# Two instructions moved in the group schedule of a two-block Swin kernel: ScalarE inverts the norms one place earlier, GpSimd prepares the input residual later

## The chip, the cores and the metric

The kernel runs on one core of a Trainium2 chip. The metric is device time in microseconds (us) of one execution; the number quoted is the median of three runs. Engines are named as in the profile: PE is TensorE (PEld its weight loads), DVE is VectorE, ACT is ScalarE, POOL is GpSimd, SP is SyncE, which here issues all DMAs.

## The reference

Two transformer blocks stand one behind the other on a float32 image tensor of 32 x 56 x 56 x 96. The first block ("swin") uses shifted 7x7 windows, 12 heads, cosine attention with a learned bias; the second ("plain") uses 8x8 windows and 6 heads. Only the first block is touched by the change. Its core, cut to what matters:

```python
xs = jnp.roll(x, (-3, -3), axis=(1, 2))            # then cut into 7x7 windows: xw
qkv = (xw @ qkv_w + qkv_b)                          # -> q, k, v, 12 heads of 8
denom = norm(q) * swapaxes(norm(k), -2, -1)
attn = einsum('whqd,whkd->whqk', q, k) / clip(denom, 1e-06) / clip(tau, 0.01)
attn = softmax(attn + bias + mask)
out = einsum('whqk,whkd->whqd', attn, v) @ proj_w + proj_b
x = shortcut + layernorm(out)                       # norm1, windows put back, rolled back
x = x + layernorm(gelu(x @ fc1_w + fc1_b) @ fc2_w + fc2_b)
```

## The kernel before, in words

The swin block is cut into 256 groups of 8 windows (one strip of 7 image rows, 4 pairs of windows; 8 groups make an image). All engines run the same kind of loop: a function `body(g, phase)` is a fixed list of steps, each with an offset d, so that step `f(d)` in body g works on group g + d. A group thus passes through the bodies as through a pipeline: its input is turned on PE in body g-2, queries, keys and values are made at the end of that body, norms and normalised keys come in body g-1, scores in body g, the mixing of values in body g+1, the projection and its layer norm in body g+2, the MLP in bodies g+3 to g+5. The order on each engine is written out by hand, and an engine takes its instructions strictly in that order. Engines meet by semaphores: `did[name]` counts how often a step was done, and `wait_ge(did[name], upto(group, ...))` holds the engine's own queue at that point.

The steps that matter here:

- `copy_turned` (L622 on ACT, L781 on DVE) copies exponentials that PE has turned (`turn_probs`, L484) out of the one PSUM bank psP. Each of a group's 4 pairs is turned in two parts; since there is one bank, `turn_probs` of a part waits until the part before it was copied (`did['probT']`). In PE's body the stretch in question reads `output(-4)`, `turn_probs(-1, 3, 0)`, `hidden(-3, 0)`, `turn_probs(-1, 3, 1)`, `hidden(-3, 1)`, `hidden(-3, 2)`, `turn_probs(0, 0, 0)`, `scores(0, 1)`. `hidden` is three matmuls (L448 to L450).
- `log_norms` and `invert_norms` (L666, L671 on ACT) take the logarithm of the squared norms of queries and keys and then exp(-0.5 x), both in place in `sq_norm`; the second waits for the first by a semaphore. `scale_k` and `scale_q` (L817, L823 on DVE) wait for the result and write `k_hat` and `q_hat`.
- `residual_x(1)` (L879 on POOL) adds a constant row to the input of group g+1 and puts the sum aside in `x_res`; that copy is used two bodies later. It reads `x_in`, of which there are two buffers, even and odd groups.
- `shift` (L873 on POOL) subtracts from the scores their greatest value `top`, which DVE finds in L738. `residual_x1` is L911, `epsilon_y` L885, which waits for DVE's L759, `result` L949.

SP runs one program of its own, in order. For each group number n it does three things: load the input of group n (L407), spread the keys of group n-2 over heads by 4 DMAs from `k_hat` to `k_heads` (L416), store the result of group n-8 (L411). A load has two waits, quoted here because they tie SP to POOL and PE:

```python
def may_load(n):
    sp.wait_ge(did['x_res'], upto(n - 2))
    sp.wait_ge(did['x_turned'], upto(n - 2))
```

So the load of group g+3 stands behind `residual_x(1)` of body g, and the spreading of group g+1 stands behind that load. PE's `scores(0, 0)` in body g+1 (L474) waits for the spreading (`did['k_spread']`). A load or a store is 3 DMAs for seven of the eight strips of an image. The last strip of an image (wy = 7) wraps around its lower edge because of the shift by 3 rows, and there `strip` issues 11 DMAs.

The plain block has 196 groups and a schedule of its own.

Of the kernel before, what the change touches and what calls it, by code (L numbers as in the profile page):

```python
# [96 lines left out]
def bcast(ap, axis, count):  # L97

    dims = [list(d) for d in ap.ap]
    dims.insert(axis, [0, count])  # L100
    return bass.AP(ap.tensor, ap.offset, dims)
# [19 lines left out]
def exists(group, groups):  # L121
    return not isinstance(group, int) or 0 <= group < groups
# [14 lines left out]
def swin_block(nc, cfg, src, dst, par, const, psum):  # L137
# [14 lines left out]
    with ctx:  # L152
# [5 lines left out]
        def upto(group, index=0, per=1):  # L158
            return count_for(group, index, per, groups)
# [232 lines left out]
        with nc.Block() as block:  # L392
# [43 lines left out]
            def moved(g, parity):  # L436
                return 0 if isinstance(g, int) and g < 0 else dma_total(parity, g // 2 + 1)
# [170 lines left out]
            def _(act):  # L608
                act.preload_act_table_set(EXP_SET)

                def body(g, phase):
# [4 lines left out]
                    def copy_turned(d, p, part):  # L616
                        if exists(g + d, groups):
                            act.wait_ge(did['prob_turned'], upto(g + d, 2 * p + part, 2 * PAIRS))
                            if part == 0:
                                act.wait_ge(did['mixed_made'], upto(g + d - 1, p // 2, 2))  # L620
                            to = probT[:, p, 3 * part:3 * part + 3, :].rearrange('p n q -> p (n q)')
                            nc.scalar.activation(to, psP[:, 0:3 * QT], ACT.Copy).then_inc(did['probT'], 1)  # L622

                    def exponentials(d, p):
                        if exists(g + d, groups):
                            act.wait_ge(did['shifted'], upto(g + d, p, PAIRS))
                            act.wait_ge(did['prob_turned'], upto(g + d - 1, 2 * p + 1, 2 * PAIRS))
                            nc.scalar.activation(prob[0:QT, p, :, 0:WIN], score[0:QT, p, :].rearrange('p (h k) -> p h k', k=WIN), ACT.Exp).then_inc(did['prob'], 1)  # L628
# [34 lines left out]
                    def log_norms(d):  # L663
                        if exists(g + d, groups):
                            act.wait_ge(did['sq_norm'], upto(g + d, 1, 2))
                            nc.scalar.activation(sq_norm[:, :, :], sq_norm[:, :, :], ACT.Ln).then_inc(did['log_norm'], 1)  # L666

                    def invert_norms(d):
                        if exists(g + d, groups):
                            act.wait_ge(did['log_norm'], upto(g + d))  # L670
                            nc.scalar.activation(sq_norm[:, :, :], sq_norm[:, :, :], ACT.Exp, scale=-0.5).then_inc(did['inv_norm'], 1)  # L671

                    def square_y(d, bank):
                        if exists(g + d, groups):
                            act.wait_ge(did['proj_made'], upto(g + d))
                            act.wait_ge(did['y_var'], upto(g + d - 1))
                            nc.scalar.activation(y_sq[:, :, :].rearrange('p n c -> p (n c)'), psM[0:TT, bank, 0:PAIRS * DIM], ACT.Square, scale=DIM ** (-0.5)).then_inc(did['y_sq'], 1)
# [24 lines left out]
                    high_x1(-3, B)  # L702
                    square_y(-2, A)
                    log_norms(1)
                    copy_turned(-1, 3, 0)
                    invert_norms(1)
                    exponentials(0, 1)
                    copy_turned(-1, 3, 1)
                    act.preload_act_table_set(GELU_SET)
# [6 lines left out]
                    invert_totals(-1, 1)  # L716
                    copy_turned(0, 1, 0)
                run_groups(act, groups, 56, body, 16)

            @block.vector  # L720
# [141 lines left out]
            def _(pool):  # L862

                def body(g, phase):

                    def parity(d):
                        return (phase + d) % 2

                    def shift(d, p):
                        if exists(g + d, groups):  # L870
                            pool.wait_ge(did['top'], upto(g + d, p, PAIRS))
                            view = score[0:QT, p, :].rearrange('p (h k) -> p h k', k=WIN)
                            nc.gpsimd.tensor_tensor(view, view, bcast(top[0:QT, p, :], 2, WIN), ALU.subtract).then_inc(did['shifted'], 1)  # L873

                    def residual_x(d):
                        if exists(g + d, groups):
                            pool.wait_ge(s_load[parity(d)], moved(g + d, parity(d)))
                            pool.wait_ge(did['x1'], upto(g + d - 4))
                            nc.gpsimd.tensor_tensor(x_res[:, (phase + d) % 4], x_in[:, parity(d)], bcast(res_row1[0:TT, :], 1, PAIRS), ALU.add).then_inc(did['x_res'], 1)  # L879

                    def epsilon_y(d):
                        if exists(g + d, groups):
                            pool.wait_ge(did['y_var'], upto(g + d))
                            pool.wait_ge(did['y_rstd'], upto(g + d - 1))
                            nc.gpsimd.tensor_tensor(y_eps[:, :], y_var[:, :], epsilon[:, :], ALU.add).then_inc(did['y_eps'], 1)  # L885

                    def rstd_y(d):
                        if exists(g + d, groups):
                            pool.wait_ge(did['y_eps'], upto(g + d))
                            pool.wait_ge(did['y_norm'], upto(g + d - 1))  # L890
                            nc.gpsimd.tensor_tensor(y_rstd[:, :], y_eps[:, :], half_power[:, :], ALU.pow).then_inc(did['y_rstd'], 1)
# [15 lines left out]
                    def residual_x1(d):  # L907
                        if exists(g + d, groups):
                            pool.wait_ge(did['x1'], upto(g + d))
                            pool.wait_ge(did['x2'], upto(g + d - 4))  # L910
                            nc.gpsimd.tensor_tensor(x1_res[:, (phase + d) % 4], x1[:, :, :], bcast(res_row2[0:TT, :], 1, PAIRS), ALU.add).then_inc(did['x1_res'], 1)  # L911
# [13 lines left out]
                    def epsilon_z(d):  # L925
                        if exists(g + d, groups):
                            pool.wait_ge(did['z_var'], upto(g + d))
                            pool.wait_ge(did['z_rstd'], upto(g + d - 1))
                            nc.gpsimd.tensor_tensor(z_eps[:, :], z_var[:, :], epsilon_sum[:, :], ALU.add).then_inc(did['z_eps'], 1)
# [18 lines left out]
                            pool.wait_ge(s_store[parity(d)], moved(g + d - 2, parity(d)))  # L948
                            nc.gpsimd.tensor_tensor(x2[:, parity(d)], z_ln[:, :, :], x1_res[:, (phase + d) % 4], ALU.add).then_inc(did['x2'], 1)  # L949

                    residual_x(1)
                    epsilon_z(-5)
                    rstd_z(-5)
                    norm_z(-5)
# [1 line left out]
                    shift(0, 0)  # L956
                    shift(0, 1)
                    residual_x1(-3)
                    epsilon_y(-2)
                    rstd_y(-2)  # L960
                    square_z(-4)
# [3 lines left out]
                    shift(0, 2)  # L965
                    shift(0, 3)
                run_groups(pool, groups, 56, body, 16)


# [716 lines left out]
```

## Time and profile before

| | |
|---|---|
| median of 3 runs | 7357.88 us (7355.99 to 7358.86) |
| time of the profiled execution | 7357.88 us |
| its span in the trace | 7355.7 us, mean granted TensorE clock 0.99 |
| PE busy | 7116.4 us (97%) |
| PEld busy | 5479.5 us (74%) |
| ACT busy | 6066.2 us (82%) |
| DVE busy | 5960.6 us (81%) |
| POOL busy | 5785.7 us (79%) |
| DMA | 214.37 MB, mean 29 GB/s |

The span is what the trace covers; the profiled execution took 2.2 us more than it. A matmul's record covers its way through the array and overlaps the next one's, so a busy PE is not a PE that could not have gone faster: gaps in its issue are seen better in the starts of the instructions and in the waits of PEld. The swin block fills roughly the first 4380 us of the span and the plain block the rest.

### The profile page before, as it was taken

To read this page: it belongs to the slowest core of one execution; us is meant where nothing else is said; L and a number is where in the kernel's file an instruction comes from. 1 tells how busy PE (TensorE), PEld (TensorE's weight loads), DVE (VectorE), ACT (ScalarE), POOL (GpSimd) and SP (SyncE) were. 2 spreads that over 40 slices of the span, in tenths; PEclk is the share of its full clock that TensorE was granted. 3 is DMA by queue.
4 is the path that set the end of the run, shared out by engine and by line. 5 is a ranking of instruction groups with operands and counts; after the bars stand their busy time and mean duration, and the time that the engine had idled before them with its cause. 6 is when DMAs were issued, how large, how long until landed. Compare 5 with 4: busy or idle time off the path is not lost. (4 is left out here: it accounts for less than half of the span.)

```text
span 7355.7 us, 316783 instructions
## 1 busy us (share of the span) xinstructions
PE 7116.4 (97%) x113246; PEld 5479.5 (74%) x113246; DVE 5960.6 (81%) x12718; ACT 6066.2 (82%) x11264; POOL 5785.7 (79%) x6469
## 2 busy tenths in 40 slices
PE   6999999999999999999999997999999999999999
PEld 4777777777777777777777775777777777777777
DVE  4898888888888888888888875777777777777776
ACT  4888888888888888888888876887887887887888
POOL 3899999899998999989999885666666666666665
PEclk9999999999999999999999998999999999999999
DMA  0111111111111111111111101111111111111111
GB/s 19 30 30 30 30 30 30 30 29 31 30 30 29 30 30 30 30 30 30 30 30 30 29 24 25 30 30 29 29 30 29 30 30 29 30 30 29 30 29 27
DMA packets 342621, 214.37 MB, mean 29 GB/s; under 512 B 265624, under 2 KB 341144, under 8 KB 341144
## 3 DMA queue, kind: packets, MB, share of 16 engines
q1 hardware_dynamic: 341146, 194.49, 10.9%
q8 instruction: 951, 15.58, 0.9%
q14 instruction: 524, 4.29, 0.2%
HBM read 78.66 MB, written 77.07 MB: 21 GB/s over the span
## 5 line engine op out<-in xcount | busy, mean ns | idle before, releaser
L873 POOL TENSOR_TENSOR swin_score<-swin_score,swin_top 113x588 f32<-113x588 f32 x1024 | 1178.8, 1171 | 72.2 <-DVE swin_top L738 68.8
L1561 POOL TENSOR_TENSOR plain_k_heads<-plain_k_hat,plain_head_mask 96x512 f32<-96x512 f32 x392 | 398.9, 1037 | 914.5 <-DVE plain_k_hat L1452 914.5
L484 PE MATMUL swin_ps_probs<-swin_ident,swin_prob 113*128 113x113 f32 x6144 | 1014.5, 274 | 62.1 <-ACT swin_probT L622 9.8
L622 ACT ACTIVATE swin_probT<-swin_ps_probs 128x339 f32<-128x339 f32 x1792 | 805.2, 449 | 303.2 <-PE swin_ps_probs L484 250.8
L484 PEld LDWEIGHTS swin_ps_probs<-swin_ident,swin_prob 113*128 113x128 f32 x6144 | 627.2, 141 | 496.9 <-ACT swin_probT L622 239.0
L733 DVE TENSOR_TENSOR swin_score<-swin_ps_scores,swin_bias_tab 113x588 f32<-113x588 f32 x1024 | 740.5, 765 | 71.6 <-PE swin_ps_scores L474 38.6
L738 DVE TENSOR_REDUCE swin_top<-swin_score 113x12 f32<-113x588 f32 x1024 | 730.3, 754 | 0.0
L628 ACT ACTIVATE swin_prob<-swin_score 113x588 f32<-113x588 f32 x1024 | 713.8, 697 | 0.1
L1439 DVE TENSOR_REDUCE plain_top<-plain_ps_scores 128x6 f32<-128x384 f32 x784 | 432.6, 552 | 277.2 <-PE plain_ps_scores L1214 277.2
L566 PE MATMUL swin_ps_dense<-swin_w_fc,swin_hid 128*98 128x96 f32 x6144 | 584.5, 252 | 1.4 <-ACT swin_hid L689 1.4
L1340 ACT ACTIVATE plain_probT<-plain_ps_probs 128x384 f32<-128x384 f32 x784 | 382.2, 488 | 225.6 <-PE plain_ps_probs L1238 225.4
L566 PEld LDWEIGHTS swin_ps_dense<-swin_w_fc,swin_hid 128*98 128x98 f32 x6144 | 555.5, 168 | 1.9 <-ACT swin_hid L689 1.7
L1279 PE MATMUL plain_ps_dense<-plain_w_fc,plain_hid 128*128 128x96 f32 x4704 | 552.3, 274 | 1.7 <-ACT plain_hid L1352 1.7
L1279 PEld LDWEIGHTS plain_ps_dense<-plain_w_fc,plain_hid 128*128 128x128 f32 x4704 | 540.7, 192 | 3.0 <-ACT plain_hid L1352 3.0
L1352 ACT ACTIVATE plain_hid<-plain_ps_dense,plain_b_fc 128x512 f32<-128x512 f32 x588 | 404.6, 688 | 149.8 <-PE plain_ps_dense L1191 131.9
L498 PEld LDWEIGHTS swin_ps_mixed<-swin_probT,swin_v_heads 128*32 128x32 f32 x24576 | 392.4, 110 | 151.9 <-issue 90.4
L474 PE MATMUL swin_ps_scores<-swin_k_heads,swin_q_hat 32*49 32x196 f32 (+1 forms) x12288 | 463.1, 337 | 14.0 <-issue 13.7
L498 PE MATMUL swin_ps_mixed<-swin_probT,swin_v_heads 128*32 128x49 f32 x24576 | 463.1, 209 | 0.6 <-issue 0.6
L1441 DVE TENSOR_TENSOR plain_score<-plain_ps_scores,plain_top 128x384 f32<-128x384 f32 x784 | 436.9, 557 | 27.0
L501 PE MATMUL swin_ps_mixed<-swin_probT,swin_sum_heads 128*32 128x196 f32 x6144 | 435.5, 330 | 0.0
L1346 ACT ACTIVATE plain_prob<-plain_score 128x384 f32<-128x384 f32 x784 | 404.1, 515 | 3.3 <-DVE plain_score L1441 3.3
L689 ACT ACTIVATE swin_hid<-swin_ps_dense,swin_b_fc 128x392 f32<-128x392 f32 x768 | 395.2, 585 | 7.6 <-PE swin_ps_dense L450 4.5
(189 smaller groups left out, 21291.4 us busy)
## 6 DMA issues: line engine op xcount, KB each, us to landing
swin_k_heads<-swin_k_hat SPq DMA_DIRECT2D x1024, 36.8 KB
plain_x_in<-between_blocks SPq DMA_DIRECT2D x784, 48.0 KB, 2.2
out_dram<-plain_x SPq DMA_DIRECT2D x784, 48.0 KB, 2.0
swin_x_in<-in_x SPq DMA_DIRECT2D x224, 136.5 KB
between_blocks<-swin_x SPq DMA_DIRECT2D x224, 136.5 KB
swin_x_in<-in_x SPq DMA_DIRECT2D x224, 19.5 KB
between_blocks<-swin_x SPq DMA_DIRECT2D x224, 19.5 KB
swin_x_in<-in_x SPq DMA_DIRECT2D x224, 2.6 KB
```

The source lines that it names most:

```text
L474: last = nc.tensor.matmul(psS[half * HALF:half * HALF + rows, band, p % 2 * BC:(p % 2 + 1) * BC], q_hat[part, parity(d), w * WIN:w * WIN + ...
L484: last = nc.tensor.transpose(psP[:, n * QT:(n + 1) * QT], prob[0:QT, p, 2 * hp:2 * hp + 2, :].rearrange('p h k -> p (h k)'), ident[0:QT, 0 ...
L498: nc.tensor.matmul(psO[32 * band:32 * band + 32, first:first + WIN], v_heads[:, (phase + d) % 4, 2 * p + half, band, n, :], probT[:, p, ba ...
L501: last = nc.tensor.matmul(psO[32 * band:32 * band + 32, SUMS:SUMS + 2 * TT], sum_heads[:, n, :], all_windows(probT[:, 2 * h:2 * h + 2, ban ...
L566: last = nc.tensor.matmul(psM[0:TT, bank, p * DIM:(p + 1) * DIM], hid[:, c, p * TT:(p + 1) * TT], w_fc2[:, c, :], start=c == 0, stop=c == ...
L622: nc.scalar.activation(to, psP[:, 0:3 * QT], ACT.Copy).then_inc(did['probT'], 1)
L628: nc.scalar.activation(prob[0:QT, p, :, 0:WIN], score[0:QT, p, :].rearrange('p (h k) -> p h k', k=WIN), ACT.Exp).then_inc(did['prob'], 1)
L733: nc.vector.tensor_tensor(score[0:QT, p, :].rearrange('p (b n) -> p b n', b=BANDS), psS[0:QT, :, p % 2 * BC:(p % 2 + 1) * BC], kind, ALU.a ...
L738: nc.vector.tensor_reduce(top[0:QT, p, :], score[0:QT, p, :].rearrange('p (h k) -> p h k', k=WIN), AX.X, ALU.max).then_inc(did['top'], 1)
L873: nc.gpsimd.tensor_tensor(view, view, bcast(top[0:QT, p, :], 2, WIN), ALU.subtract).then_inc(did['shifted'], 1)
L1279: last = nc.tensor.matmul(psM[0:TT, bank, p * DIM:(p + 1) * DIM], hid[:, c, p * TT:(p + 1) * TT], w_fc2[:, c, :], start=c == 0, stop=c == ...
L1441: nc.vector.tensor_tensor(shifted, from_psum, bcast(greatest, 3, WIN), ALU.subtract).then_inc(did['shifted'], 1)
```

## The change

Two steps change their place inside a body of the swin block; no instruction is added or taken away and no wait is changed.

```diff
@@ scalar engine, body(g, phase)
                     square_y(-2, A)
                     log_norms(1)
+                    invert_norms(1)
                     copy_turned(-1, 3, 0)
-                    invert_norms(1)
                     exponentials(0, 1)
                     copy_turned(-1, 3, 1)
@@ gpsimd engine, body(g, phase)
-                    residual_x(1)
                     epsilon_z(-5)
                     rstd_z(-5)
                     norm_z(-5)
...
                     shift(0, 0)
                     shift(0, 1)
                     residual_x1(-3)
+                    residual_x(1)
                     epsilon_y(-2)
                     rstd_y(-2)
                     square_z(-4)
```

On ACT, this is one piece of the difference in the row of instructions, in the steady part of the swin block. `swin_sq_norm` are the squared norms, `swin_probT` the copied part of the turned exponentials.

```order
 L677 ACTIVATE swin_y_sq<-swin_ps_dense 98x384
 L666 ACTIVATE swin_sq_norm<-swin_sq_norm 96x784
-L622 ACTIVATE swin_probT<-swin_ps_probs 128x339
-L671 ACTIVATE swin_sq_norm<-swin_sq_norm 96x784
+L671 ACTIVATE swin_sq_norm<-swin_sq_norm 96x784
+L622 ACTIVATE swin_probT<-swin_ps_probs 128x339
 L628 ACTIVATE swin_prob<-swin_score 113x12x49
 L622 ACTIVATE swin_probT<-swin_ps_probs 128x339
```

The copy of the first part of pair 3 (first L622) now stands behind both passes over the norms instead of between them.

On POOL, one body of the steady part before the change, from the last two `shift` steps of the body ahead on. `swin_x_res<-swin_x_in` (L879) is `residual_x`; `swin_x_res<-swin_x` (L911) is `residual_x1`, whose buffer number is left out of the name.

```order
L873 TENSOR_TENSOR swin_score<-swin_score,swin_top 113x588 x2
L879 TENSOR_TENSOR swin_x_res<-swin_x_in,swin_res_row 98x384
L929 TENSOR_TENSOR swin_z_eps<-swin_z_var,swin_epsilon_sum 98x4
L935 TENSOR_TENSOR swin_z_rstd<-swin_z_eps,swin_half_power 98x4
L942 TENSOR_TENSOR swin_z_ln<-swin_z_gain,swin_z_rstd 98x384
L949 TENSOR_TENSOR swin_x<-swin_z_ln,swin_x_res 98x384
L873 TENSOR_TENSOR swin_score<-swin_score,swin_top 113x588 x2
L911 TENSOR_TENSOR swin_x_res<-swin_x,swin_res_row 98x384
L885 TENSOR_TENSOR swin_y_eps<-swin_y_var,swin_epsilon 98x4
```

The same stretch of POOL with the change:

```order
L873 TENSOR_TENSOR swin_score<-swin_score,swin_top 113x588 x2
L929 TENSOR_TENSOR swin_z_eps<-swin_z_var,swin_epsilon_sum 98x4
L935 TENSOR_TENSOR swin_z_rstd<-swin_z_eps,swin_half_power 98x4
L942 TENSOR_TENSOR swin_z_ln<-swin_z_gain,swin_z_rstd 98x384
L949 TENSOR_TENSOR swin_x<-swin_z_ln,swin_x_res 98x384
L873 TENSOR_TENSOR swin_score<-swin_score,swin_top 113x588 x2
L911 TENSOR_TENSOR swin_x_res<-swin_x,swin_res_row 98x384
L879 TENSOR_TENSOR swin_x_res<-swin_x_in,swin_res_row 98x384
L885 TENSOR_TENSOR swin_y_eps<-swin_y_var,swin_epsilon 98x4
```

L879 went from ahead of L929 to behind L911, past seven instructions. The rows of PE, DVE and SP are the same before and after.

## Rows read from the trace of the kernel before

**Rows 1.** Windows: start:end, length, busy PE PEld DVE ACT POOL, PEclk, DMA share, GB/s.
```profile
184.00:4230.00 4046.00, 3990.14 (x68355) 3045.79 (x68354) 3602.67 (x6039) 3514.81 (x6521) 3677.92 (x3865) 1.00 0.12 30
```

**Rows 2.** Waits of PEld, window 1000 to 3500: total us, times, longest.
```profile
PEld swin_ps_probs L484 <- ACT swin_probT L622: 158.9, 447, 0.4
```

**Rows 3.** Timeline of ACT around the norms: start us, length us, instruction, idle before.
```profile
2025.35 0.86 ACT L666 ACTIVATE swin_sq_norm<-swin_sq_norm 96x784 f32<-96x784 f32 x1
2026.48 0.46 ACT L622 ACTIVATE swin_probT<-swin_ps_probs 128x339 f32<-128x339 f32 x1 [0.27 <-PE swin_ps_probs L484]
2026.83 0.84 ACT L671 ACTIVATE swin_sq_norm<-swin_sq_norm 96x784 f32<-96x784 f32 x1
2027.58 0.70 ACT L628 ACTIVATE swin_prob<-swin_score 113x588 f32<-113x588 f32 x1
```

**Rows 4.** Timeline of PE (last two passes of `hidden`) and of PEld (turns), same body.
```profile
2028.07 0.34 PE L449 MATMUL swin_ps_dense<-swin_x1T_low,swin_w_fc_high 96*128 96x392 f32 x1
2028.25 0.34 PE L450 MATMUL swin_ps_dense<-swin_x1T_high,swin_w_fc_low 96*128 96x392 f32 x1
...
2026.99 0.30 PEld L484 LDWEIGHTS swin_ps_probs<-swin_ident,swin_prob 113*128 113x128 f32 x3 [0.32 <-ACT swin_probT L622]
...
2028.65 0.30 PEld L484 LDWEIGHTS swin_ps_probs<-swin_ident,swin_prob 113*128 113x128 f32 x3 [0.39 <-ACT swin_probT L622]
```

**Rows 5.** Timeline of DVE: first search for the greatest score, and `scale_k`.
```profile
2020.60 0.76 DVE L738 TENSOR_REDUCE swin_top<-swin_score 113x12 f32<-113x588 f32 x1
...
2027.80 0.62 DVE L817 SCALAR_TENSOR_TENSOR swin_k_hat<-swin_qk,swin_inv_tau,swin_sq_norm 96x392 f32<-96x392 f32 x1 [0.73 <-ACT swin_sq_norm L671]
```

**Rows 6.** Timeline of POOL, one body.
```profile
2017.90 1.00 POOL L879 TENSOR_TENSOR swin_x_res<-swin_x_in,swin_res_row 98x384 f32<-98x384 f32 x1
...
2022.15 2.30 POOL L873 TENSOR_TENSOR swin_score<-swin_score,swin_top 113x588 f32<-113x588 f32 x2
2024.41 1.32 POOL L911 TENSOR_TENSOR swin_x_res<-swin_x,swin_res_row 98x384 f32<-98x384 f32 x1
2026.68 0.20 POOL L885 TENSOR_TENSOR swin_y_eps<-swin_y_var,swin_epsilon 98x4 f32<-98x4 f32 x1 [0.95 <-DVE swin_y_var L759]
```

**Rows 7.** Timeline of SP's queue: start us, length of the issues us, DMAs.
```profile
2019.09 1.95 SPq L407 DMA_DIRECT2D swin_x_in<-in_x  x3
2028.53 3.10 SPq L416 DMA_DIRECT2D swin_k_heads<-swin_k_hat  x4
...
2035.74 9.56 SPq L407 DMA_DIRECT2D swin_x_in<-in_x  x11
2045.43 3.09 SPq L416 DMA_DIRECT2D swin_k_heads<-swin_k_hat  x4
...
2168.89 8.81 SPq L407 DMA_DIRECT2D swin_x_in<-in_x  x11
```

**Rows 8.** Timeline of PE: where `scores(0, 0)` starts in two bodies.
```profile
2034.88 0.89 PE L474 MATMUL swin_ps_scores<-swin_k_heads,swin_q_hat 32*64 32x196 f32 x24
...
2051.53 0.89 PE L474 MATMUL swin_ps_scores<-swin_k_heads,swin_q_hat 32*64 32x196 f32 x24
```

**Rows 9.** Page, DMA issues: KB each, median us from issue to landing.
```profile
plain_x_in<-between_blocks SPq DMA_DIRECT2D x784, 48.0 KB, 2.2
```

**Rows 10.** Timelines of SP and PE where `scores` once waited for the spreading.
```profile
1578.34 3.10 SPq L416 DMA_DIRECT2D swin_k_heads<-swin_k_hat  x4
...
1584.93 0.90 PE L474 MATMUL swin_ps_scores<-swin_k_heads,swin_q_hat 32*64 32x196 f32 x24 [0.18 <-DMA swin_k_heads<-swin_k_hat]
```

**Rows 11.** Timeline of PE, `scores(0, 0)` in three bodies; its own loop jumps back in one.
```profile
1278.62 0.89 PE L474 MATMUL swin_ps_scores<-swin_k_heads,swin_q_hat 32*64 32x196 f32 x24
...
1299.23 1.58 PE L474 MATMUL swin_ps_scores<-swin_k_heads,swin_q_hat 32*64 32x196 f32 x24 [3.89 <-issue]
...
1317.88 0.89 PE L474 MATMUL swin_ps_scores<-swin_k_heads,swin_q_hat 32*64 32x196 f32 x24
```

**Rows 12.** Windows, as Rows 1, behind the next such jump.
```profile
2238.60:2242.00 3.40, 3.13 (x75) 2.29 (x78) 1.45 (x3) 0.41 (x1) 1.87 (x3) 0.50 0.18 49
```

## The prediction

> **What bounds the kernel now.** I read the windows first. Over the steady part of the swin block PE is busy 3990 of 4046 us [rows 1], no other engine above 91%: PE sets the period, or what holds PE up does. The starts of `scores(0, 0)` in neighbouring bodies give that period, 2051.53 - 2034.88 = 16.65 us [rows 8], and 256 groups pass through.
>
> Next the waits of PEld, since a matmul's record hides short gaps. In 2500 us PE's turns (L484) waited 447 times for ACT's copy L622, three times in each of about 149 periods [rows 2]. Two of the three stand where ACT's part of the change is: 0.32 us before the turn at 2026.99 and 0.39 us before the one at 2028.65 [rows 4]. So here PE and ACT hand one PSUM bank to and fro, and a late copy on ACT is a late PE.
>
> Last SP's queue and POOL. At a strip of the ordinary kind the load starts at 2019.09, and the spreading of keys at 2028.53: SP has nothing to do for over 7 us between [rows 7], as it waits for `k_hat`. At the last strip of an image 11 DMAs take 9.56 us, from 2035.74 to 2045.30, and the spreading follows 0.13 us behind. There the slack is used up already. Of the 32 such loads most take 8.81 us and 9.56 is a long one [rows 7]; I take 8.9.
>
> **ACT: the inverse of the norms ahead of the copy.** Before, the logarithm ends at 2025.35 + 0.86 = 2026.21, ACT is idle for 0.27 us until PE has turned, copies from 2026.48 to 2026.94, and PE goes on at 2026.99 [rows 3, 4], 0.05 us behind the copy. With the change the inverse stands ahead of the copy. It needs the logarithm, so it starts at about 2026.26 (0.05 us for a signal, the same distance) and runs 0.84 us, to 2027.10. The next ACT instruction starts 0.09 us before its end, as L628 does at 2027.58 behind L671 [rows 3]; the copy runs from 2027.01 to 2027.47 and PE's turn starts at 2027.52, 0.53 us late.
>
> Some of that comes back. PE starts its last pass of `hidden` at 2028.25; passes stand 0.18 us apart, so it could turn again at 2028.43, but starts at 2028.65 as the copy ahead isn't done [rows 4]. With the change that copy can start when the second turn is done: the turn at 2027.52 takes 0.5 us, the copy 0.46, so it is done by 2028.5, ahead of PE, which comes at 2028.43 + 0.53 = 2028.96. The 0.22 us stall is gone and 0.53 - 0.22 = 0.31 us stay. Behind it stand `scores(0, 1)`, on which DVE's next score reads hang, and DVE's copy, for which PE waits again; so I see nothing that would give the 0.31 back. 256 x 0.31 = 79 us. Bounds: 0.53 in full (136 us) if the stall at 2028.65 stays; below, a gain of the 0.22 (56 us) if the copy isn't delayed at all. I take 0.31, since each step of it has a row.
>
> What it buys: `scale_k` on DVE waited 0.73 us for the inverse [rows 5], and `k_hat` comes 0.57 us earlier (2026.26 against 2026.83). What waits for `k_hat` is SP, and `scores(0, 0)` behind it; the ordinary spreading ends its issue at 2031.63, PE comes at 2034.88 [rows 7, 8]. Nobody on the path is waiting there: worth nothing.
>
> **POOL: the residual behind residual_x1.** The instruction costs 1.00 us at either place. It leaves a place where POOL ran without a gap and comes to one where POOL idles for 0.95 us, ahead of L885 [rows 6]. The first `shift` can now start once `top` is there: 2020.60 + 0.76 + 0.06 = 2021.42 instead of 2022.15 [rows 5, 6], 0.73 us earlier. So `residual_x1` ends at 2025.73 - 0.73 = 2025.00 and `residual_x` at 2026.00, ahead of L885 at 2026.68. POOL's own work costs nothing; if that cover were gone, the wait of L885 would grow by at most the 1.00 us.
>
> What hangs on it is `x_res`: done at 2026.00 instead of 2018.90, 7.1 us later in each body, and SP's load waits for it. Queued behind that load on SP are the 4 spreading DMAs of the group that PE needs next, and then a store.
>
> In an ordinary group the load moves from 2019.09 to 2026.2 and takes 1.95 us [rows 7], to 2028.15; the spreading starts at about 2028.3, no later than the 2028.53 of before. Nothing lost; the load itself is turned a body later.
>
> In the last strip of an image the load starts at 2035.74 + 7.1 = 2042.8 and ends at 2051.7 (8.9 us). The spreading starts at 2051.9, its fourth DMA three quarters into the 3.09 us, at 2054.2 [rows 7]. Such small DMAs land 2.2 us after issue in the nearest row [rows 9]: 2056.4. PE comes to `scores(0, 0)` at 2051.53 + 0.31 = 2051.84 [rows 8] and waits 4.5 us. All engines hang on PE, so the delay is kept. The landing is the unknown: once PE started 3.5 us behind the end of the issues [rows 10], 2.0 us more than I take; that is the worst case.
>
> A stall of that kind costs more than its length. When PE's own loop jumps back it idles 3.89 us before `scores`. From 1278.62 over 1299.23 to 1317.88 two bodies take 39.26 us instead of 33.30: 5.96 us [rows 11], 2.0 more than the idle time. The reason is the granted clock: it is 0.50, the 1.2 GHz level, in the 3.40 us behind the next such jump [rows 12]. At half speed PE does half of 3.40 us of work in that time: 1.7 us on top, which I take.
>
> The Trainium skill has this in "TensorE: Matmul & The Clock Gate", Part 1, the HAM clock gate: an idle TensorE falls to half its clock and has to be busy for a while before it is let up. By that rule the clock drops at each of these stalls, and not at ACT's 0.31 us; without it the sum would be lower by 31 x 1.7 = 53 us. The trace agrees at the jumps; whether it does so behind a wait for a DMA no row here shows.
>
> So each such strip costs 4.5 + 1.7 = 6.2 us. There are 32; the first lies in the filling of the pipeline, where bodies are longer, and is left out. 31 x 6.2 = 192 us. Bounds of one: 5.3 (loads of 8.81, landing in 2.0, 1.4 for the clock) and 9.4 (load of 9.56, landing 2.0 later, 2.1 for the clock), so 164 to 291 us. At the next strip SP catches up: the 11-DMA store is issued by about 2064.5, the next `x_res` comes at about 2065.
>
> **Sum.** 79 + 192 = 271 us on a span of 7355.7: 7627, plus the 2.2 us around the span, 7629 us. The profiled execution took 7357.88, which is the median itself, so nothing is scaled. The plain block has none of the moved steps and stays.
>
> **The rivals.**
> 1. The clock isn't lowered behind these stalls. For it: the engine waits at another place than ahead of [rows 12]. Against: equal idle time. 7629 - 53 = 7576.
> 2. The spreading lands as late as there [rows 10], because it now stands right behind 11 load DMAs whose data share the DMA engines. Against: DMA share is 0.12 [rows 1]. 31 x 2.0 = 62 more: 7691.
> 3. ACT's delay stays in full, 0.53: the later turns meet copies that are late too. 56 more: 7685.
> 4. ACT's delay is taken back at a later wait of PE (the third of [rows 2], or the one for DVE). 79 less: 7550. Against: those copies wait for PE's own turns.
> 5. The long load is hidden (POOL comes to `residual_x` earlier than I reckon, or SP issues faster). Only ACT's part is left: 7437. Against: it would have to be 4.5 us.
> 6. The other side, at L817: the path that sets the period runs through the norms. Then 0.57 us earlier on ACT ends DVE's wait of 0.73, the scores follow and PE's 0.22 us stall goes: 7358 - 56 = 7302. It decides if PE's turn at 2026.99 isn't delayed, for which the inverse would have to fit into the 0.27 us that ACT is idle; it takes 0.84 [rows 3].
>
> **How the numbers follow.** Forecast 60%, its own range 7600 to 7660. Rivals 1 to 6: 8, 10, 8, 7, 4 and 3%. The time is the forecast's, 7629. For 8 in 10 the range takes in rivals 1 to 3, the bounds of the landing and the clock in part: 7560 to 7710. Only rival 6 isn't slower: faster by over 0.2% (about what a measurement of this kernel can tell from no change) 2%, within 0.2% 1%, slower 97%.
>
> **What the profile will show.** ACT: L671 starts 0.05 us behind L666, the copy L622 behind it without idle time, and PEld's turn waits about 0.8 us instead of 0.32; the wait of 0.39 us at the turn after it is gone. Period 16.95 us. DVE's wait before L817 is near nothing. POOL: L879 between L911 and L885, and a shorter wait of L885. SP: 11-DMA loads end about 7 us later, spreading right behind. PE: about 31 waits of 4 to 5 us at L474 for the spreading, each with a granted clock of 0.50 behind it. I am wrong on ACT if the period stays at 16.65, and on POOL if no such waits stand at L474.

## The result and the profile after

The change makes the kernel slower: 7623.82 us (median of 4 runs, 7623.17 to 7624.95) against 7356.93 us (4 runs), a ratio of 1.0363 with a 95% interval of 1.0344 to 1.0381. The forecast was 7629 us in a range of 7560 to 7710. The profiled execution took 7628.68 us, its span is 7626.5 us, 270.8 us more than before; 271 was the forecast for it. The time is lost in two places, as foreseen, but not in the shares foreseen.

First the longer period. Timeline of PE after, starts of `scores(0, 0)` in two neighbouring bodies and of `scores(0, 1)` between them; columns as in the rows ahead of the prediction (start us, length us, instruction, idle time before and what ended it):

```profile
2104.54 0.89 PE L474 MATMUL swin_ps_scores<-swin_k_heads,swin_q_hat 32*64 32x196 f32 x24
2115.62 0.89 PE L474 MATMUL swin_ps_scores<-swin_k_heads,swin_q_hat 32*64 32x196 f32 x24
2121.41 0.89 PE L474 MATMUL swin_ps_scores<-swin_k_heads,swin_q_hat 32*64 32x196 f32 x24
```

The period is 16.87 us where it was 16.65 [rows 8]. ACT, PE and PEld between them show why, to be read beside [rows 3, 4]:

```profile
2111.65 0.87 ACT L666 ACTIVATE swin_sq_norm<-swin_sq_norm 96x784 f32<-96x784 f32 x1
2112.55 0.86 ACT L671 ACTIVATE swin_sq_norm<-swin_sq_norm 96x784 f32<-96x784 f32 x1
2113.32 0.43 ACT L622 ACTIVATE swin_probT<-swin_ps_probs 128x339 f32<-128x339 f32 x1
2113.65 0.70 ACT L628 ACTIVATE swin_prob<-swin_score 113x588 f32<-113x588 f32 x1
...
2113.80 0.51 PE L484 MATMUL swin_ps_probs<-swin_ident,swin_prob 113*128 113x113 f32 x3 [0.48 <-ACT swin_probT L622]
...
2115.05 0.34 PE L450 MATMUL swin_ps_dense<-swin_x1T_high,swin_w_fc_low 96*128 96x392 f32 x1
2115.23 0.45 PE L484 MATMUL swin_ps_probs<-swin_ident,swin_prob 113*128 113x113 f32 x3
...
2113.80 0.30 PEld L484 LDWEIGHTS swin_ps_probs<-swin_ident,swin_prob 113*128 113x128 f32 x3 [0.81 <-ACT swin_probT L622]
```

The inverse L671 starts 0.03 us behind the logarithm, the copy L622 follows it with no idle time and ends at 2113.75, and PE's turn starts at 2113.80. PEld waited 0.81 us for it, 0.32 before. The turn after it, at 2115.23, follows the last pass of `hidden` by 0.18 us and has no wait left.

Then the last strip of an image. SP and PE around one of them:

```profile
1876.71 9.24 SPq L407 DMA_DIRECT2D swin_x_in<-in_x  x11
1886.08 3.10 SPq L416 DMA_DIRECT2D swin_k_heads<-swin_k_hat  x4
...
1868.77 0.89 PE L474 MATMUL swin_ps_scores<-swin_k_heads,swin_q_hat 32*64 32x196 f32 x24
...
1890.55 1.57 PE L474 MATMUL swin_ps_scores<-swin_k_heads,swin_q_hat 32*64 32x196 f32 x24 [4.84 <-DMA swin_k_heads<-swin_k_hat]
...
1910.39 0.89 PE L474 MATMUL swin_ps_scores<-swin_k_heads,swin_q_hat 32*64 32x196 f32 x24
```

The 11-DMA load is issued right up to 1885.95, the spreading comes 0.13 us behind it, and PE stands idle for 4.84 us until its data land. The windows (start:end, length, busy PE PEld DVE ACT POOL, PEclk, DMA share, GB/s) show the clock in the stall, behind it and after:

```profile
1886.10:1890.10 4.00, 0.00 (x0) 0.00 (x0) 0.48 (x1) 1.42 (x3) 2.32 (x3) 1.00 0.15 41
1890.10:1897.00 6.90, 6.45 (x90) 4.11 (x91) 2.80 (x5) 1.63 (x4) 2.58 (x3) 0.51 0.07 20
1897.00:1903.00 6.00, 5.51 (x53) 4.82 (x53) 4.38 (x9) 4.89 (x10) 2.59 (x4) 1.00 0.09 30
```

From 1890.10, 0.45 us before the stall ends, to 1897.00 PE is granted half its clock, 1.2 GHz; that stretch was 3.40 us in [rows 12]. The waits of PE over the swin block count most of these stalls, and SP's waits in the window 1000 to 3500 show what it waits for now (total us, times, longest):

```profile
PE swin_ps_scores L474 <- DMA swin_k_heads<-swin_k_hat: 129.8, 29, 5.8
...
SPq L407 <- POOL swin_x_res L879: 1109.2, 122, 13.2
```

By the starts of its instructions PE idles at L474 at all 32 last strips; at the first, which the forecast left out, for 2.56 us. The view puts most of these waits down to the spreading and a few to "issue".

And POOL, where `residual_x` has filled part of a gap that was there:

```profile
2107.74 2.30 POOL L873 TENSOR_TENSOR swin_score<-swin_score,swin_top 113x588 f32<-113x588 f32 x2 [0.19 <-DVE swin_top L738]
2110.00 1.00 POOL L911 TENSOR_TENSOR swin_x_res<-swin_x,swin_res_row 98x384 f32<-98x384 f32 x1
2110.96 1.33 POOL L879 TENSOR_TENSOR swin_x_res<-swin_x_in,swin_res_row 98x384 f32<-98x384 f32 x1
2112.99 0.20 POOL L885 TENSOR_TENSOR swin_y_eps<-swin_y_var,swin_epsilon 98x4 f32<-98x4 f32 x1 [0.70 <-DVE swin_y_var L759]
```

To put numbers on the stalls of a whole trace I took the starts of `scores(0, 0)` in groups 12 to 249, among which are 30 last strips. "Stall" is below how much longer than the median the body ahead of such a start took, "behind" the same for the body after it. With both edits the mean stall is 4.7 us (4.5 to 5.8) and the mean behind 2.3 (1.4 to 3.3), together 7.0 us. At all 30 there is a stretch of half clock, of 6.8 us at 25 of them. It begins before the stall is over, so that of its mean of 6.5 us only 4.8 lie behind the stall; half of 4.8 is 2.4, about what the body behind took longer.

### The profile page after: what moved, and what is told of

The parts are those of the page before. It is cut to its first block and busy times, and to the rows that moved or that the text cites. A ratio compares the mean times of both kernels' runs of the same rounds, so it can differ in the third digit from the quotient of the medians.

```text
span 7626.5 us, 316787 instructions
## 1 busy us (share of the span) xinstructions
PE 7138.1 (94%) x113246; PEld 5539.7 (73%) x113246; DVE 5876.3 (77%) x12718; ACT 6103.2 (80%) x11264; POOL 5687.3 (75%) x6469
## 5 line engine op out<-in xcount | busy, mean ns | idle before, releaser
L622 ACT ACTIVATE swin_probT<-swin_ps_probs 128x339 f32<-128x339 f32 x1792 | 806.2, 450 | 316.5 <-PE swin_ps_probs L484 285.7
L484 PEld LDWEIGHTS swin_ps_probs<-swin_ident,swin_prob 113*128 113x128 f32 x6144 | 649.7, 142 | 542.3 <-ACT swin_probT L622 262.9
L474 PE MATMUL swin_ps_scores<-swin_k_heads,swin_q_hat 32*64 32x196 f32 (+1 forms) x12288 | 485.2, 350 | 159.2 <-DMA swin_k_heads<-swin_k_hat 129.8
L498 PEld LDWEIGHTS swin_ps_mixed<-swin_probT,swin_v_heads 128*32 128x32 f32 x24576 | 411.5, 114 | 160.6 <-issue 107.2
L498 PE MATMUL swin_ps_mixed<-swin_probT,swin_v_heads 128*32 128x49 f32 x24576 | 484.0, 214 | 0.6 <-issue 0.6
L635 ACT ACTIVATE swin_inv_total<-swin_ps_mixed 96x196 f32<-96x196 f32 x512 | 169.3, 331 | 371.2 <-PE swin_ps_mixed L501 368.4
L501 PE MATMUL swin_ps_mixed<-swin_probT,swin_sum_heads 128*32 128x196 f32 x6144 | 453.4, 341 | 0.0
L474 PEld LDWEIGHTS swin_ps_scores<-swin_k_heads,swin_q_hat 32*49 32x49 f32 (+1 forms) x12288 | 260.6, 129 | 263.8 <-issue 168.4
```

Source lines behind the costliest of these rows:

```text
L474: last = nc.tensor.matmul(psS[half * HALF:half * HALF + rows, band, p % 2 * BC:(p % 2 + 1) * BC], q_hat[part, parity(d), w * WIN:w * WIN + ...
L484: last = nc.tensor.transpose(psP[:, n * QT:(n + 1) * QT], prob[0:QT, p, 2 * hp:2 * hp + 2, :].rearrange('p h k -> p (h k)'), ident[0:QT, 0 ...
L498: nc.tensor.matmul(psO[32 * band:32 * band + 32, first:first + WIN], v_heads[:, (phase + d) % 4, 2 * p + half, band, n, :], probT[:, p, ba ...
L501: last = nc.tensor.matmul(psO[32 * band:32 * band + 32, SUMS:SUMS + 2 * TT], sum_heads[:, n, :], all_windows(probT[:, 2 * h:2 * h + 2, ban ...
```

## The experiments

All times are medians of 4 runs, beside runs of the kernel before on the same chip: 7352.36 us for the two half ways of `residual_x` and for the kernel with both orders on ScalarE, 7355.86 us for the other four. Differences and ratios are taken against that kernel before.

### ScalarE's edit alone

```diff
                     log_norms(1)
+                    invert_norms(1)
                     copy_turned(-1, 3, 0)
-                    invert_norms(1)
```

> Only ScalarE's edit is made: invert_norms ahead of copy_turned(-1, 3, 0); residual_x stays first in GpSimd's body. Theory: this edit alone makes the longer period of the undisturbed bodies (16.87 instead of 16.64 us), through the late copy that TensorE waits for, so 256 x 0.22 = 57 us: 7357 + 57 = 7414 us, and no waits for the spreading at L474. Rival: the longer period comes from GpSimd's other timing (its shifts now overlap other VectorE work), then the period here is 16.64 us and the time 7357 us. The prediction's own figure for this part was 79 us: 7436 us.

Measured: 7410.34 us, 54 us more, ratio 1.0076 (1.0060 to 1.0093). Timeline of PE:

```profile
2302.83 0.89 PE L474 MATMUL swin_ps_scores<-swin_k_heads,swin_q_hat 32*64 32x196 f32 x24
2313.90 0.89 PE L474 MATMUL swin_ps_scores<-swin_k_heads,swin_q_hat 32*64 32x196 f32 x24
2319.69 0.89 PE L474 MATMUL swin_ps_scores<-swin_k_heads,swin_q_hat 32*64 32x196 f32 x24
```

A period of 16.86 us, no wait for the spreading, and the last strips cost nothing. The longer period is ACT's edit wholly; the rival that put it on GpSimd is out.

### GpSimd's edit alone

```diff
-                    residual_x(1)
                     epsilon_z(-5)
...
                     residual_x1(-3)
+                    residual_x(1)
```

> Only GpSimd's edit is made: residual_x(1) behind residual_x1(-3); ScalarE keeps its old order. Theory: period 16.64 us as before, and 31 stalls at L474. TensorE comes 0.22 us earlier than with both edits, so a stall is 4.7 us instead of 4.5, and with some 2.4 us for the clock behind it one costs 7.1 us: 7357 + 31 x 7.1 = 7577 us. The prediction's own figure was 192 us: 7549 us. Rival: if the longer period comes from GpSimd, the period is 16.87 us and the time above 7600 us.

Measured: 7572.76 us, 217 us more, ratio 1.0295 (1.0278 to 1.0312). The median period is 16.65 us. Timeline of PE around one last strip, and the waits of PE over the swin block:

```profile
2267.69 0.89 PE L474 MATMUL swin_ps_scores<-swin_k_heads,swin_q_hat 32*64 32x196 f32 x24
...
2289.14 1.58 PE L474 MATMUL swin_ps_scores<-swin_k_heads,swin_q_hat 32*64 32x196 f32 x24 [4.73 <-DMA swin_k_heads<-swin_k_hat]
...
2307.99 0.89 PE L474 MATMUL swin_ps_scores<-swin_k_heads,swin_q_hat 32*64 32x196 f32 x24
...
PE swin_ps_scores L474 <- DMA swin_k_heads<-swin_k_hat: 139.8, 28, 6.0
```

Two bodies take 40.30 us instead of 33.30. Over the 30 strips the mean stall is 5.1 us and the mean behind 2.1, 7.1 together (in an execution of 7580.89 us, 8 us above the median). The two edits alone cost 54 + 217 = 271 us, both at once 267: nearly independent.

### The long load cut to three DMAs

```diff
                     may_load(image * 8 + wy)
-                    strip(image, wy, x_in[:, wy % 2], ...)
+                    strip(image, min(wy, 6), x_in[:, wy % 2], ...)
```

and the two waits for the load's semaphore count 3 DMAs for each strip; both edits of the change are in. This kernel never reads the rows of the last strip, so its output is not the reference's; the compute engines do the same work.

> Both edits, but the load of the last strip of each image is the 3 DMAs of an ordinary strip (it reads the rows of the strip ahead of it, so the input of every eighth group is another one, of the same size); the stores keep their 11 DMAs. Theory: the stalls at L474 come from the 11 load DMAs that stand ahead of the spreading in SyncE's queue, so they vanish wholly: 7624 - 31 x 7.0 = 7407 us, period 16.87 us in all bodies. Rival: the late x_res itself, or the data of the load on the DMA engines, delays the spreading; then part of the stalls stays and the time is above 7450 us.

Measured: 7402.41 us, ratio 1.0064 (1.0047 to 1.0081). SP's queue at a last strip (it is the one whose store, L411, still has 11 DMAs), and PE:

```profile
1927.30 1.83 SPq L407 DMA_DIRECT2D swin_x_in<-in_x  x3
1929.28 3.29 SPq L416 DMA_DIRECT2D swin_k_heads<-swin_k_hat  x4
1932.86 8.91 SPq L411 DMA_DIRECT2D between_blocks<-swin_x  x11
...
1919.52 0.89 PE L477 MATMUL swin_ps_scores<-swin_k_heads,swin_q_hat 32*64 32x196 f32 x24
...
1936.39 0.89 PE L477 MATMUL swin_ps_scores<-swin_k_heads,swin_q_hat 32*64 32x196 f32 x24
```

(The line numbers are 3 higher in this kernel.) The `x_res` is as late as with the change and the load moves as many bytes, but it is issued in 1.83 us instead of 9.2. All stalls are gone, the period stays at 16.87, and the time is 8 us below that of ScalarE's edit alone. So the late `x_res` hurts only by the length of the issue that stands behind it and ahead of the spreading; neither the data on the DMA engines nor the late residual itself costs anything that these times show. What the short load saves in the kernel without the change was not run; PE has no wait at its last strips.

### Half of the way on GpSimd, twice

```diff
-                    residual_x(1)
                     epsilon_z(-5)
...
                     result(-5)
+                    residual_x(1)        # residual_after_result
                     shift(0, 0)
+                    residual_x(1)        # residual_between_shifts, instead
                     shift(0, 1)
```

> The kernel before, with residual_x(1) on GpSimd moved only as far as behind result(-5), ahead of the two shifts: x_res comes 3.25 us later than before instead of 7.1 us. With the full move alone the stall at L474 is about 4.8 us. Theory: the stall follows x_res one to one, so it is 4.8 - 3.85 = 0.95 us at 31 strips. If the clock stays up behind so short a stall: 7356 + 29 = 7385 us. Rival: any stall costs the clock too, some 2.3 us each: 7456 us. Second rival: the stall has a threshold elsewhere (the landing) and there is none here: 7356 us.

> The kernel before, with residual_x(1) on GpSimd behind result(-5) and shift(0, 0), ahead of shift(0, 1): x_res comes 4.65 us later than before. Theory: stall of 4.8 - 2.45 = 2.35 us at 31 strips. If the clock stays at its upper level: 7356 + 73 = 7429 us; rival, the clock falls behind each of them as behind the long ones: 7356 + 31 x (2.35 + 2.3) = 7500 us.

Measured: 7401.66 us (49 us more, ratio 1.0070, 1.0052 to 1.0087) and 7493.33 us (141 us more, ratio 1.0189, 1.0172 to 1.0206). Timelines of PE, one last strip of the first and one of the second:

```profile
1934.94 0.90 PE L474 MATMUL swin_ps_scores<-swin_k_heads,swin_q_hat 32*64 32x196 f32 x24 [0.97 <-DMA swin_k_heads<-swin_k_hat]
```

```profile
1541.26 0.89 PE L474 MATMUL swin_ps_scores<-swin_k_heads,swin_q_hat 32*64 32x196 f32 x24
...
1560.73 1.57 PE L474 MATMUL swin_ps_scores<-swin_k_heads,swin_q_hat 32*64 32x196 f32 x24 [2.75 <-DMA swin_k_heads<-swin_k_hat]
```

The first one's `scores` run at 0.90 us, the length at full clock; the second one's at 1.57, the length at half clock. Counted over 30 strips each:

| kernel | x_res later by (us, expected) | mean stall | mean behind | strips with half clock | sum x 31 |
|---|---|---|---|---|---|
| residual_after_result | 3.25 | 1.22 | 0.41 | 5 | 51 |
| residual_between_shifts | 4.65 | 2.71 | 2.02 | 28 | 147 |
| pool_only | 7.1 | 5.06 | 2.08 | 30 | 221 |

The last column, against 49, 141 and 217 us measured, is the strips' cost by the traces. In them `x_res` comes 3.30, 4.66 and 7.08 us later in the undisturbed bodies, and the stall follows it nearly one to one, as it must if the queue is what links them (1.4 us more delay gives 1.5 more stall, 2.4 more gives 2.35). In each kernel the stall is about 2.0 us shorter than the delay: that much room there was. The clock does not follow one to one: its price is nearly all there at 2.7 us of idle time and hardly there at 1.2. Four of the five strips of the first kernel that lost clock had stalls of 2.3 to 2.8 us, the fifth one of 1.2. For the second kernel my main case, that the clock stays up, was wrong and its rival, 7500 us, right; for the first the expectation of 7385 was short by 17 us, since the mean stall was longer than 0.95 and five strips lost clock.

### The copy ahead of the exponentials

```diff
                     invert_norms(1)
-                    exponentials(0, 1)
                     copy_turned(-1, 3, 1)
+                    exponentials(0, 1)
```

in the kernel before, with nothing else changed.

> The kernel before with one other edit: on ScalarE copy_turned(-1, 3, 1) stands ahead of exponentials(0, 1) instead of behind it. Theory: the copy then starts at about 2027.6 in the body looked at, instead of 2028.17, so the 0.22 us stall of TensorE at the turn behind hidden(-3, 2) goes, with 0.05 us for the weights that it can then load ahead: 0.27 x 256 = 69 us less, 7288 us. With the 0.22 us alone 7301 us. Rival: TensorE is held by another partner just behind (VectorE's copy, the next handover), which gives the gain back: 7357 us.

Measured: 7297.14 us, ratio 0.9921 (0.9904 to 0.9938): 59 us less, faster than both kernels. ACT and PE:

```profile
1997.54 0.85 ACT L671 ACTIVATE swin_sq_norm<-swin_sq_norm 96x784 f32<-96x784 f32 x1
1998.28 0.44 ACT L622 ACTIVATE swin_probT<-swin_ps_probs 128x339 f32<-128x339 f32 x1
1998.62 0.70 ACT L628 ACTIVATE swin_prob<-swin_score 113x588 f32<-113x588 f32 x1
...
1998.96 0.35 PE L450 MATMUL swin_ps_dense<-swin_x1T_high,swin_w_fc_low 96*128 96x392 f32 x1
1999.14 0.45 PE L484 MATMUL swin_ps_probs<-swin_ident,swin_prob 113*128 113x113 f32 x3
1999.53 0.89 PE L474 MATMUL swin_ps_scores<-swin_k_heads,swin_q_hat 32*64 32x196 f32 x24
```

The copy is done before PE wants the bank, the turn follows the last pass by 0.18 us, and `scores` follows the turn by 0.39 us. The median period is 16.44 us. Of the 0.27 us expected 0.20 came. In the median of the undisturbed bodies `scores(0, 1)` stands 0.29 us earlier behind `scores(0, 0)`, but two turns later, where PE waits for DVE's copy L781 (0.47 us at 2003.87), only 0.22 are left. The period explains 0.20 x 256 = 51 of the 59 us; of the rest most lies in the filling of the pipeline, where the first 12 bodies are 7.3 us shorter together. Here the 0.22 us stall read off [rows 4] is taken for itself, which shows that such gaps of PE, too short for the waits of the PE row, are real time.

### Both orders on ScalarE at once

`invert_norms` ahead of the first copy, and the second copy ahead of the exponentials.

> Only ScalarE's order is changed, by both moves at once: invert_norms ahead of copy_turned(-1, 3, 0), and copy_turned(-1, 3, 1) ahead of exponentials(0, 1). Alone the first made the period 0.22 us longer, the second 0.20 us shorter. Theory: both act on the same two handovers of psP in series; once the first copy is late, TensorE comes late to the second handover and its stall there is gone already, so the second move gives nothing: 7410 us, period 16.87 us. Rival: the two add up: period 16.66 us, 7353 us.

Measured: 7421.35 us, ratio 1.0094 (1.0077 to 1.0111), period 16.92 us. Nothing is added up, as expected; but it is 69 us slower than the kernel before, where ScalarE's edit alone was 54. The period, 0.05 us longer than there, makes 13 of those 15 us. Timeline of ACT, then PEld, in one body:

```profile
2007.77 0.45 ACT L622 ACTIVATE swin_probT<-swin_ps_probs 128x339 f32<-128x339 f32 x1 [0.60 <-PE swin_ps_probs L484]
...
2013.69 0.37 ACT L640 ACTIVATE swin_inv_total<-swin_inv_total 96x196 f32<-96x196 f32 x1
2013.97 0.43 ACT L622 ACTIVATE swin_probT<-swin_ps_probs 128x339 f32<-128x339 f32 x1
...
2014.45 0.29 PEld L484 LDWEIGHTS swin_ps_probs<-swin_ident,swin_prob 113*128 113x128 f32 x3 [0.41 <-ACT swin_probT L622]
```

ACT now waits 0.60 us for the second turn, with the exponentials behind the wait, and comes late to its next copy: that one stands directly behind L640 with no idle time, where with ScalarE's edit alone ACT had been waiting 0.42 us for the turn, so now ACT and not PE's turn decides when it is done.

## Why the prediction was right, point by point, and where it was off

- **What bounds.** PE and the handover of psP between PE and ACT: shown by the two reorderings of ACT, which move the period by +0.22 and -0.20 us without touching PE's work.
- **ACT, first handover.** Forecast 0.53 us late; the turn stood 2026.99 - 2018.24 = 8.75 us behind `scores(0, 0)` and stands 2113.80 - 2104.54 = 9.26 behind it now: 0.51. In the body of before, L474 starts at:

```profile
2018.24 0.89 PE L474 MATMUL swin_ps_scores<-swin_k_heads,swin_q_hat 32*64 32x196 f32 x24
2029.09 0.89 PE L474 MATMUL swin_ps_scores<-swin_k_heads,swin_q_hat 32*64 32x196 f32 x24
```

- **ACT, what stays.** Forecast 0.31 us a group, 79 us. It is 0.22 in the period and 54 us in the run of this edit alone. This term was mis-sized. One part was not reckoned: for a turn that doesn't wait PE loads the weights ahead, and `scores(0, 1)` then follows it by 0.39 us (2115.23 to 2115.62), where behind the waiting turn it took 0.44 (2028.65 to 2029.09). PEld shows the load 0.17 us ahead of the turn at 2115.23:

```profile
2115.06 0.41 PEld L484 LDWEIGHTS swin_ps_probs<-swin_ident,swin_prob 113*128 113x128 f32 x3
```

By the medians of the undisturbed bodies the delay is 0.51 us at the first turn (forecast 0.53), 0.28 at the second (forecast 0.31), 0.22 at `scores(0, 1)`, and 0.22 from there to the end of the body.

- **k_hat earlier, worth nothing.** DVE's wait at L817 fell from 0.73 us to 0.16 and nobody was faster for it: with ScalarE's edit alone the period only grew. A new wait of 0.7 us stands before L773 for POOL's L917, off the path.
- **POOL's own work, nothing.** L879 in its new place took 1.33 us, not 1.00, and L885 still waits 0.70 us for DVE. The cover holds; with the long load gone the edit costs nothing that the times show.
- **The stall.** Forecast 4.5 us, measured 4.7 in the mean, as the 11-DMA loads took 9.0 us in the mean, not 8.9, and PE came 0.09 us earlier. The path through SP's queue is shown by the short load and by the two half ways. The landing took what the nearest row had suggested; the 3.5 us of [rows 10] did not become the rule.
- **The clock.** Forecast 1.7 us, measured 2.3. Mis-sized: I took half of one stretch of 3.40 us, and at most of these stalls the stretch was twice as long. Half of it was the right price only for the part behind the stall, 4.8 us in the mean. The Trainium skill's rule ("TensorE: Matmul & The Clock Gate", Part 1, the HAM clock gate) that an idle TensorE falls to half its clock held behind waits for a DMA too.
- **The sum.** One strip costs 7.0 us, not 6.2, so 31 of them 217 us instead of 192; the period costs 0.22 x 256 = 57 us instead of 79. The two misses, +25 and -22, cancel. That the total came out within about 5 us is partly luck; the runs of the single edits are the fair test, and there the two terms were off by 25 and 25 us.
- **The rivals.** None came true. Rival 4 gave the 0.31 us back at a later wait of PE; 0.09 of it did go, but ahead of such a wait, by `scores(0, 1)`, and the 0.22 that were left stayed.

One thing stays open: why the half clock begins where it does within a stall, up to 4.2 us before its end, so that the price behind stalls of like length went from 1.4 to 3.3 us.

## What to carry to other kernels

When a step that releases a DMA is moved, read what is queued behind that DMA on its issuing engine, and for the longest case of it, not for the common one: here 7 strips of 8 had room for 7 us of delay and the eighth for only about 2. In a handover of one buffer between two engines, an engine's idle time ahead of an instruction is not room for a longer one: 0.27 us of idle time was filled with 0.84 us of work. And where a copy that another engine waits for stands behind work that nobody waits for soon, putting it first can be worth nearly the whole stall (0.20 of 0.22 us here), as long as that copy does not itself wait: with both orders at once it waited 0.60 us, and the work behind it came late.

## What the runs showed of the hardware

TensorE lost its full clock at idle times shorter than the 3.89 us of [rows 11]: at 28 of 30 stalls of 2.4 to 3.3 us, and at 5 of 30 of 0.6 to 2.8 us, against all 60 of 4.5 us and more in the two kernels with the full delay. It was then granted half its clock for 3.4 or 6.8 us, three times 10.2, so that a stall of 2.7 us cost 4.7.

On POOL the time of an elementwise instruction went with its place more than with its kind. L911 took 1.32 us and L879 1.00 [rows 6]; with L879 behind it L911 takes 1.00 and L879 1.33. The rows of DVE's work on the split of the input (L828), in the body of [rows 6] and in the one shown above with the change:

```profile
2023.82 1.05 DVE L828 TENSOR_TENSOR swin_xT_low<-swin_xT,swin_xT_high 96x392 fp32r<-96x392 f32 x1 [0.56 <-ACT swin_xT_high L653]
...
2110.12 1.30 DVE L828 TENSOR_TENSOR swin_xT_low<-swin_xT,swin_xT_high 96x392 fp32r<-96x392 f32 x1 [0.56 <-ACT swin_xT_high L653]
```

Before, L911 starts at 2024.41, while L828 runs; with the change L879 does, at 2110.96, and L911 starts ahead of L828. Over the whole trace of before, the 243 L911 that start while L828 runs take 1.3 us or more and the other 13 take 1.0; with the change, of the 220 L879 that start so all but one are long, and the other 36 take 1.0. So whichever of the two starts while L828 runs pays about 0.33 us for it. What the two engines share there was not tried.
